# A new order of the local step, ScalarE's tables loaded by hand, and the last queries of a unit normalised on VectorE

**Profile.** How to read it: one execution, slowest core, us unless ns; L and a number is a source line. 1 busy time by engine, 2 the same in 40 slices (tenths; PEclk the granted TensorE clock), 3 DMA queues, 4 the chain that set the end, 5 groups by cost and what they waited for, 6 DMA issues and landing times.

```text
span 494.6 us, 9616 instructions; the slowest of 8 cores (483.2 to 494.6 us)
## 1 busy us (share of the span) xinstructions
PE 371.4 (75%) x3608; PEld 261.8 (53%) x3608; DVE 303.0 (61%) x825; ACT 234.7 (47%) x449; POOL 196.1 (40%) x226
## 2 busy tenths in 40 slices
PE   1985993993759696876797879796779696977574
PEld 0874582682235564643465556564456465654463
DVE  2485463744839485638684949484958485939402
ACT  1241622440336565444555656466556645655431
POOL 0033000243526364525453646363636463636211
PEclk9987597897658889697797979789988979989857
DMA  5264597000020105010100050106010601020100
GB/s 168 55 168 122 165 245 238 6 1 1 0 64 1 44 1 172 1 28 2 42 26 19 4 200 1 44 2 219 2 42 3 220 1 44 1 66 1 43 3 8
DMA packets 19481, 30.63 MB, mean 62 GB/s; under 512 B 6624, under 2 KB 13931, under 8 KB 18667
## 3 DMA queue, kind: packets, MB, share of 16 engines
q1 hardware_dynamic: 19435, 30.01, 20.5%
HBM read 22.04 MB, written 0.10 MB: 45 GB/s over the span
## 4 chain that ended last, share of the span: by engine, by line
issue 32%; POOL 25%; PE 13%; DVE 5%; ACT 0%; POOLq 0%; DVEq 0%; ACTq 0%
POOL heads L1535 12%; POOL heads L1543 5%; PE bank L1074 5%; POOL probs L1549 4%; PE bank L1142 2%; PE bank L1055 2%; POOL lnr L1564 1%; PE bank L1149 1%; PE bank L1157 1%; DVE row_top L1402 1%; DVE probs L1408 1%; PE bank L1069 1%; DVE rowsum L1412 1%; DVE xn L1431 1%; PE bank L1134 1%
## 5 line engine op out<-in xcount | busy, mean ns | idle before, releaser
L1037 PE MATMUL bank<-wqkv,xs 128*128 128x512 f32 x108 | 76.4, 825 | 14.1 <-ACT xs L1243 11.8
L1535 POOL TENSOR_TENSOR heads<-kept,turned 128x512 f32<-128x512 f32 x54 | 68.1, 1272 | 27.3 <-DVE turned L1357 27.3
L1543 POOL TENSOR_TENSOR heads<-heads,factor 128x512 f32<-128x512 f32 x54 | 55.2, 1044 | 57.8 <-DVE factor L1394 57.8
L1549 POOL TENSOR_TENSOR probs<-probs,rowinv 128x512 f32<-128x512 f32 x22 | 22.6, 1043 | 86.6 <-DVE rowinv L1415 86.6
L1248 ACT ACTIVATE squares<-bank 128x512 f32<-128x512 f32 x54 | 32.0, 598 | 36.4 <-PE bank L1037 36.4
L1402 DVE TENSOR_REDUCE row_top<-bank 128x8 f32<-128x512 f32 x22 | 15.2, 692 | 54.1 <-PE bank L1074 54.1
L1351 DVE TENSOR_TENSOR kept<-bank,cos_l 128x512 f32<-128x512 f32 x54 | 37.0, 686 | 15.5 <-ACT squares L1248 15.5
L1037 PEld LDWEIGHTS bank<-wqkv,xs 128*128 128x128 f32 x108 | 23.4, 252 | 34.9 <-ACT xs L1243 15.4
L1055 PE MATMUL bank<-ident,heads 128*128 128x128 f32 x216 | 33.9, 293 | 5.1 <-POOL heads L1543 4.8
L1357 DVE TENSOR_TENSOR turned<-bank,sin_l 128x512 f32<-128x512 f32 x54 | 36.8, 681 | 0.0
L1043 PE MATMUL bank<-wqkv,xs 128*128 128x512 f32 x56 | 31.9, 654 | 6.1 <-DVE turned L1357 6.1
(11 more groups left out here) (191 smaller groups left out, 782.1 us busy)
## 6 DMA issues: line engine op xcount, KB each, us to landing
wqkv<-in_L_ffn_Wqkv SPq DMA_DIRECT2D x6, 1536.0 KB, 7.8
v_win<-v_raw SPq DMA_DIRECT2D x21, 256.0 KB, 3.1
v_win<-v_raw SPq DMA_DIRECT2D x18, 128.0 KB, 3.0
w<-in_L_ffn_W SPq DMA_DIRECT2D x6, 341.0 KB, 8.0
w_ew<-in_L_ffn_ew SPq DMA_DIRECT2D x2, 512.0 KB, 4.9
w<-in_L_ffn_W SPq DMA_DIRECT2D x2, 384.0 KB
s_wk<-in_L_xattn_W_K SPq DMA_DIRECT2D x1, 512.0 KB, 8.5
s_wq<-in_L_xattn_W_Q SPq DMA_DIRECT2D x1, 512.0 KB, 9.2
```

The source lines that it names most:

```text
L1037: pe.matmul(QK[p % 2][:], xs[:, 0:P], wqkv[:, layer % 2, first:first + 512], start=True, stop=True).then_inc(qk_out, 1)
L1535: pool.tensor_tensor(heads[:, p, :], kept[:, p, :], turned[:, p, :], ALU.add).then_inc(joined, 1)
L1543: pool.tensor_tensor(h, h, r, ALU.mult).then_inc(normed, 1)
L1549: pool.tensor_tensor(p, p, r, ALU.mult).then_inc(probs_done, 1)
```

**Starting point.**

| | before |
|---|---|
| median of 3 runs | 494.74 us |
| lowest, highest | 490.44, 497.52 us |
| profiled execution, its own time | 496.39 us |
| profiled execution, span of the slowest core | 494.6 us |
| spans of the 8 cores | 483.2 to 494.6 us |
| granted TensorE clock of the 8 cores | 0.843 to 0.868 |
| PE, DVE, ACT, POOL busy (share of the span) | 371.4 (75%), 303.0 (61%), 234.7 (47%), 196.1 (40%) us |
| first and last `xs` shift of the local layers | start at 121.1 and 442.2 us |

**Reference program.**

```python
def shift_tokens(t):                       # second half of the columns comes from the row before
    a, s = jnp.split(t, 2, -1)
    s = jnp.pad(s, ((0, 0), (1, 0), (0, 0)))[:, :-1]
    return jnp.concatenate([a, s], -1)

def attn_layer(x, Wqkv, qs, ksc, Wo):      # 16 heads of 64, window 32
    q, k, v = (sh(q), sh(k), sh(v))        # of x @ Wqkv
    q = l2norm(q) * qs
    k = l2norm(k) * ksc
    q = q * cos * scale + rotate_half(q) * sin * scale
    k = k * cos * inv + rotate_half(k) * sin * inv
    out = local_attention(q, k, v)         # each window of 32 sees itself and the window before; softmax
    return out.transpose(0, 2, 1, 3).reshape(b, n, INNER) @ Wo

def ffn_layer(x, g, bln, W1, b1, W2, b2):  # 128 -> 2 x 341 -> 128
    xn = (x - mu) / jnp.sqrt(var + 1e-05) * g + bln
    a, gate = jnp.split(xn @ W1 + b1, 2, -1)
    return a * jax.nn.gelu(gate, approximate=False) @ W2 + b2

x = x + tanh(g_xattn[0]) * wide_cross_attention(layernorm(x), ctx)      # 8 heads of 128
x = x + tanh(g_ffn[0]) * mixture_of_experts(layernorm(x))               # 8 experts, top 2, and a shared one
x = x + tanh(g_xattn[1]) * narrow_cross_attention(layernorm(x), ctx)    # 16 heads of 8
y = layernorm(x)
for i in range(6):
    y = attn_layer(shift_tokens(y), Wqkv[i], q_scale[i], k_scale[i], Wo[i]) + y
    y = ffn_layer(shift_tokens(y), ln_g[i], ln_b[i], W1[i], b1[i], W2[i], b2[i]) + y
return x + tanh(g_ffn[1]) * y
```

**Patch.** Seven things are done at once. (1) PE turns the rows of the unit after next, and ScalarE shifts them, at the end of a step instead of at the start of the following one; on PE that is ahead of the last scores of `next`. (2) ScalarE's function tables are loaded by explicit instructions; the tiny gelu that used to bring its table in is gone, and the exponential's table is loaded at the end of a step. (3) The first exponential of a unit with two groups comes after the last two head copies instead of before them. (4) GpSimd's last product with the norms (part 3, queries of heads 8 to 15) moves to VectorE, with a semaphore of its own. (5) Two small `tensor_scalar` operations of the norm chain become `scalar_tensor_tensor` with a tile of constants. (6) The two halves of GpSimd's `add_bias` are taken apart and stand earlier in a step. (7) Tables are loaded by hand in the mixture of experts and in the first block as well.

```diff
--- before.py
+++ after.py
@@ -74,6 +74,7 @@
 WHOLES = counted(lambda u: u[2] == WHOLE)
 CHUNKS_OF = lambda u: (2, 0, 3, 1) if u[2] == WHOLE else (2, 3)
 PIECES = counted(lambda u: len(CHUNKS_OF(u)))
+NORMS = counted(lambda u: 3 if u[2] == WHOLE else 2)
 HALVES_OF = lambda u: len(CHUNKS_OF(u)) // 2
 HALVES = counted(HALVES_OF)
 BLOCKS_OF = lambda u: () if u[2] != WHOLE else (1,) if u[3] else (0, 1)
@@ -518,14 +519,18 @@
 
     @block.scalar
     def _(act):
+        act.preload_act_table_set("sigmoid_and_others")
         act.wait_ge(route_out, 1)
         act.activation(prob[:].rearrange("p t e -> p (t e)"), ROUTER[:, 0:TILES * E], ACT.Sigmoid).then_inc(routed, 1)
+        act.preload_act_table_set("gelu_and_others")
         for c in range(E):
             act.wait_ge(hid_out, c + 1)
             act.activation(hT[:, c, :], HB[c % 4][:, 0:WINDOW], ACT.Gelu).then_inc(read_by_act, 1)
+        act.preload_act_table_set("silu_and_others")
         for c in range(HS):
             act.wait_ge(hid_out, E + c + 1)
             act.activation(gT[:, c, :], HB[c][:, 0:WINDOW], ACT.Silu).then_inc(read_by_act, 1)
+        act.preload_act_table_set("exp_and_others")
         after.scalar(act)
 
     @block.vector
@@ -901,9 +906,10 @@
     midb = sbuf("midb", [P, D])
     st = sbuf("st", [P, 6])
     mv = sbuf("mv", [P, 2, 2])
-    first_use = sbuf("first_use", [P, WHOLES[-1]])
     lnr = sbuf("lnr", [P, 2, 2])
     minus_half = sbuf("minus_half", [P, 1])
+    floor = sbuf("floor", [P, HEADS])
+    magic = sbuf("magic", [P, HEADS], I32)
     xn = sbuf("xn", [P, D])
     xnT = sbuf("xnT", [P, P])
     gel = sbuf("gel", [P, FC, P])
@@ -923,8 +929,8 @@
     squared, head_copied, exp_done, prob_copied = (
         sem(n) for n in ("squared", "head_copied", "exp_done", "prob_copied"))
     root_step = sem("root_step")
-    normed, keys_kept, mid_done, xn_done, hidden_done, x_done = (
-        sem(n) for n in ("normed", "keys_kept", "mid_done", "xn_done", "hidden_done", "x_done"))
+    normed, normed_last, keys_kept, mid_done, xn_done, hidden_done, x_done = (
+        sem(n) for n in ("normed", "normed_last", "keys_kept", "mid_done", "xn_done", "hidden_done", "x_done"))
     summed, inverted = sem("summed"), sem("inverted")
     rotated, max_step, shifted = (sem(n) for n in ("rotated", "max_step", "shifted"))
     ln_step, ln_root, midb_done, tables_done, bias_ready = (
@@ -978,6 +984,8 @@
         for buffer in (xs, kT, qT, aT):
             pool.memzero(buffer[:]).then_inc(setup_done, 1)
         pool.memset(minus_half[:], -0.5).then_inc(setup_done, 1)
+        pool.memset(floor[:], -1e-24).then_inc(setup_done, 1)
+        pool.memset(magic[:], 0x5F3759DF - (1 << 30)).then_inc(setup_done, 1)
 
     beside.scalar, beside.gpsimd = set_up, set_zeros
     layer_norm(mem, "ln4", x_in, x_all, bank, ident, None, beside, valid[:], small_loaded)
@@ -1044,7 +1052,10 @@
                       start=True, stop=True).then_inc(v_out, 1)
 
         def transpose_heads(n, p):
-            pe.wait_ge(normed, PIECES[n] + p + 1)
+            if p == 3:
+                pe.wait_ge(normed_last, WHOLES[n] + 1)
+            else:
+                pe.wait_ge(normed, NORMS[n] + p + 1)
             if p < 2:
 
                 need(pe, prob_copied, GROUPS[n] - (p == 0 and n > 0 and both_blocks(n - 1)))
@@ -1161,7 +1172,6 @@
 
         def step(this, next):
             if keys(next):
-                transpose_x(next)
                 project_qk(next, 0)
                 project_qk(next, 1)
             if whole(this):
@@ -1200,12 +1210,15 @@
                 down(this, 0)
                 down(this, 1)
                 down(this, 2)
+            if keys(next + 1):
+                transpose_x(next + 1)
             if whole(next):
                 scores(next, GROUPS_OF(UNITS[next]) - 1)
 
         pe.wait_ge(wo_loaded, 16)
         pe.wait_ge(w2_loaded, 16 * FC)
         pe.wait_ge(band_ready, 1)
+        transpose_x(0)
         for s in range(-1, len(UNITS)):
             step(s, s + 1)
 
@@ -1282,10 +1295,6 @@
             act.activation(xnT[:], MX[0][:, 0:P], ACT.Identity, scale=ln_scale[:, layer:layer + 1],
                            bias=ln_shift[:, layer:layer + 1]).then_inc(xn_copied, 1)
 
-        def load_gelu(n):
-
-            act.activation(first_use[:, WHOLES[n]:WHOLES[n] + 1], valid[:, 0:1], ACT.Gelu)
-
         def gelu(j):
             layer = UNITS[j][0]
             act.wait_ge(gate_out, WHOLES[j] + 1)
@@ -1295,8 +1304,6 @@
                                bias=bias1[0:ROWS[c], layer, 1, c:c + 1]).then_inc(gelu_done, 1)
 
         def step(this, next):
-            if keys(next):
-                shift_x(next)
             if both_blocks(this):
                 exp(this, 1)
             elif whole(this):
@@ -1316,7 +1323,7 @@
             if whole(next):
                 square(next, 3)
             if whole(this):
-                load_gelu(this)
+                act.preload_act_table_set("gelu_and_others")
             if keys(next):
                 keep_keys(next)
                 copy_values(next, 0)
@@ -1326,14 +1333,19 @@
             if whole(this):
                 copy_normed(this)
                 gelu(this)
-            if both_blocks(next):
-                exp(next, 0)
             if whole(next):
                 copy_head(next, 2)
                 copy_head(next, 3)
+            if keys(next + 1):
+                shift_x(next + 1)
+            if whole(this):
+                act.preload_act_table_set("exp_and_others")
+            if both_blocks(next):
+                exp(next, 0)
 
         act.wait_ge(small_loaded, 16 * N_SMALL)
-        act.wait_ge(setup_done, 5)
+        act.wait_ge(setup_done, 7)
+        shift_x(0)
         for s in range(-1, len(UNITS)):
             step(s, s + 1)
 
@@ -1366,7 +1378,7 @@
             if p % 2 == 1:
                 minus_a = factor[:, p // 2, 0, :]
                 dve.wait_ge(root_step, base + 2)
-                dve.tensor_scalar(minus_a, minus_a, -1.0, -1e-24, ALU.mult, ALU.min).then_inc(root_step, 1)
+                dve.scalar_tensor_tensor(minus_a, minus_a, -1.0, floor[:], ALU.mult, ALU.min).then_inc(root_step, 1)
 
         def root(n, half, k):
 
@@ -1377,11 +1389,10 @@
             base = NF * (HALVES[n] + half)
             minus_a, y, t = factor[:, half, 0, :], factor[:, half, 1, :], factor[:, half, 2, :]
             if k == 0:
-                need(dve, normed, min(PIECES[n - 1] + 2 * half + 2, PIECES[n]) if n else 0)
+                need(dve, normed, NORMS[n])
             dve.wait_ge(root_step, base + 3 + k)
             if k == 0:
-                ins = dve.tensor_scalar(y.bitcast(I32), minus_a.bitcast(I32), -0.5, float(0x5F3759DF - (1 << 30)),
-                                        ALU.mult, ALU.add)
+                ins = dve.scalar_tensor_tensor(y.bitcast(I32), minus_a.bitcast(I32), -0.5, magic[:], ALU.mult, ALU.add)
             elif k in (1, 4):
                 ins = dve.tensor_tensor(t, y, y, ALU.mult)
             elif k in (2, 5):
@@ -1393,6 +1404,13 @@
             else:
                 ins = dve.scalar_tensor_tensor(y, t, 80.0, y, ALU.add, ALU.mult)
             ins.then_inc(root_step, 1)
+
+        def normalise_last(n):
+
+            dve.wait_ge(root_step, NF * (HALVES[n] + 2))
+            dve.wait_ge(joined, PIECES[n] + 4)
+            r = factor[:, 1, 1, 8:16].unsqueeze(2).broadcast_to([P, 8, HD])
+            dve.tensor_tensor(by_head(heads[:, 3, :]), by_head(heads[:, 3, :]), r, ALU.mult).then_inc(normed_last, 1)
 
         def by_window(ap):
             return ap.rearrange("p (u k) -> p u k", k=SEEN)
@@ -1500,6 +1518,7 @@
             if whole(next):
                 for k in range(3, 8):
                     root(next, 1, k)
+                normalise_last(next)
             if both_blocks(next):
                 row_max(next, 0)
                 subtract_max(next, 0)
@@ -1509,7 +1528,7 @@
                 hidden(this, 2)
                 new_x(this)
 
-        dve.wait_ge(setup_done, 5)
+        dve.wait_ge(setup_done, 7)
         dve.wait_ge(small_loaded, 16 * N_SMALL)
         for s in range(-1, len(UNITS)):
             step(s, s + 1)
@@ -1548,11 +1567,13 @@
             p = probs[:, g, :].rearrange("p (u k) -> p u k", k=SEEN)
             pool.tensor_tensor(p, p, r, ALU.mult).then_inc(probs_done, 1)
 
-        def add_bias(i):
+        def set_bias(i):
             layer, t = UNITS[i][0:2]
             need(pool, x_done, WHOLES[i])
             pool.tensor_tensor(midb[:], bias2[:, layer], valid[:, t:t + 1].broadcast_to([P, D]), ALU.mult)\
                 .then_inc(bias_ready, 1)
+
+        def add_mid(i):
             pool.wait_ge(bias_ready, WHOLES[i] + 1)
             pool.wait_ge(mid_done, WHOLES[i] + 1)
             pool.tensor_tensor(midb[:], midb[:], mid[:, WHOLES[i] % 2, :], ALU.add).then_inc(midb_done, 1)
@@ -1566,6 +1587,8 @@
         def step(this, next):
             for g in groups(this) if whole(this) else ():
```

(6 more changed lines are left out.)

**After the run.** Change in run time: -3.8%.

The changed kernel took 475.0 us (median of 4 runs, 473.14 to 480.14) against 494.32 us for the kernel before, measured beside it: ratio 0.9622, 95% interval 0.9531 to 0.9712. Some executions of every kernel fall into a slower state, at a lower clock on one die or both; the ratios compare the fast executions alone, while the medians are of all. Timed again beside the last two experiments, in a set of runs of its own, it took 480.01 us, ratio 0.9746 (0.9648 to 0.9843). The profiled execution had a span of 471.9 us on its slowest core, and the eight cores 463.5 to 471.9 us (483.2 to 494.6 us before).

The account below looks back on a forecast made before the run. The local layers were taken as a chain of dependent steps with no engine full. Gains of 13.5, 4.5, 7.7 and about 2 us sum to 27.7 off 494.7, or 467; allowing for clock, 469 us, between 458 and 480.

Parts of the forecast that it names:

- The main cause: Seam of two-group steps: ScalarE's table load and exponential precede the last head copies; moved, copies come about 1.9 us earlier.
- The step with two groups: Local layers: earlier scores and x turned under them keep 1.5 us in each of 9 steps, 13.5 us.
- The step with one group: Local layers: the 1.28 us table load between x and the squares goes; about 0.9 us for 5 steps, 4.5 us.
- The small operation: L1369, 799 ns: three-operand form should take about 180; 0.55 us gained in each of 14 units, 7.7 us.
- VectorE's product: 128x512 product moved to VectorE: about 0.7 us; slower case has it delay x in 13 steps, 498 us, chance 0.02.
- Tables loaded ahead in the earlier blocks: Blocks ahead of the local layers: loading function tables ahead gives about 2 us.
- x turned early: Local layers: x turned and shifted under the scores, so projections follow directly and 1.2 us between the two goes.
- The clock: TensorE: a busier PE may be granted less clock, so the forecast is 469 us instead of 467.

Follow-up runs that it names:

- the last two experiments: The changed kernel undone except for the exponential's move and the tables loaded, 471.55 us; and the changed kernel with one more unneeded product on PE, 469.07 us.

**Why the total was right, and which steps of the prediction were not.**

The prediction said 469 us, between 458 and 480, and faster than 494.7 us; the kernel took 475.0 us, 3.8% less than before. The main cause is the one that it named first. That the time fell inside the range is in part luck: the sum took off 27.7 us and 19.7 came, one term of 7.7 us gave nothing, and the largest term was set too low. In what follows the seam is the stretch from the end of one step's new rows of x, the new x, to the first rotation (`kept`) of the next unit, and a step is the time from one new x to the next.

**The main cause.** Before the change, ScalarE loaded the exponential's table (1.28 us) and ran an exponential (0.63 us) ahead of the last two head copies of a unit with two groups of scores, so that PE stood 2.3 us before the scores. The change moves both behind the copies. With nothing but this move, and the tables loaded by hand that go with it, the kernel took 471.6 us, and the fully changed kernel on the same chip 480.0 us. The mean step fell from 24.84 us before to 22.49 us with the move alone, and to 23.42 us with the whole change. The parts overlap, though: with everything but this move the kernel took 483.0 us, still 11.6 us under the kernel before. The tables loaded by hand were never timed without the move, so their share of the gain is not separated; in the steps with two groups the trace shows the move itself, with the last row maximum 1.7 us behind the new x where it was 3.5 us.

**The step with two groups: right, its size was low.** The prediction kept 1.5 us for each of 9 steps, since VectorE's chain from the row maximum would move only by what the scores gain. The row maximum did move, from 3.3 us behind the new x to 1.8 us (core 1 of either kernel). But the first rotation moved further, from 7.1 to 4.9 us, 2.2 us. The other 0.7 us go with TensorE's clock: before, PE had stood in front of the scores and again in front of the projections, and in 10 of 14 units of core 1 the first four projection instructions ran in 3.4 to 3.8 us; after, in 11 of 14 they took 1.98 us. With the move alone x comes as late behind the scores as before, the projections take 1.98 us, and the rotation follows the row maximum by 3.1 us, where before it was 3.8 us. Over the eight cores the mean step with two groups fell from 25.5 to 23.5 us, 1.9 us, and to 22.6 us with the move alone.

**The step with one group: right for the move alone, not for the change.** The table load between x and the squares was priced at 0.9 us a step. With the move alone such a step went from 23.1 to 22.3 us at full clock, and the 0.9 us came. With the whole change it only went to 22.65 us at full clock, and the mean over the cores from 23.4 to 23.2 us, since 13 of 24 such steps lost clock. The row maximum in turn came later, at 1.8 us behind the new x instead of 1.3. Each of two parts does this by itself. With x turned early and the work of VectorE and GpSimd as it was, PE turns x before it runs the scores: row maximum at 1.7 us, step 22.64 us. With x turned late and VectorE's and GpSimd's work changed, the last head copy ends 0.2 us behind the new x instead of 0.25 us ahead of it (core 1): row maximum at 1.8 us, step 22.64 us. Why the two do not add up stays open.

**The small operation: failed.** The prediction read 799 ns at the first small operation of the norm chain, where equals take 175, as the price of its form, and took 0.55 us in each of 14 units off, 7.7 us. As a three-operand form it takes 689 ns in the mean. The time is not in the form but in GpSimd. The timeline of the kernel after, with GpSimd's join of heads running and without:

```profile
358.79 1.27 POOL L1554 TENSOR_TENSOR heads<-kept,turned 128x512 f32<-128x512 f32 x1 [0.23 <-DVE turned L1369]
...
359.33 0.75 DVE L1381 SCALAR_TENSOR_TENSOR factor<-factor,floor 128x16 f32<-128x16 f32 x1
...
366.71 1.27 POOL L1554 TENSOR_TENSOR heads<-kept,turned 128x512 f32<-128x512 f32 x1 [0.20 <-DVE turned L1369]
...
368.11 0.17 DVE L1381 SCALAR_TENSOR_TENSOR factor<-factor,floor 128x16 f32<-128x16 f32 x1
```

The first one ends at 360.08, as GpSimd's product ends at 360.06; the second finds GpSimd idle since 367.98 and takes 0.17 us. The first use in a unit, the one that was priced, took 0.75 or 0.76 us in 14 of 14 units after and 0.75 or 0.76 us in 14 of 14 before. This term gave nothing. The form of the kernel before, which reads one tensor, waited as long. The Trainium skill has the rule in "SBUF — State Buffer", section "Who interferes with whom": a VectorE instruction with two inputs in SBUF contends with a GpSimd instruction that reads SBUF, and whoever comes second waits for the other to finish. The trace agrees for the three-operand form: 0.75 us, ending 0.02 us behind GpSimd's product, against 0.17 us.

**VectorE's product: failed as a cost.** It was feared to delay the new x by 0.7 us a step. It takes 0.69 us, but lies in time that VectorE would have waited for PE. With it back on GpSimd steps at full clock are as long, 22.72 against 22.75 us, and the kernel took 480.3 us, ratio 0.9698, between the 0.9622 and 0.9746 of the changed kernel's two timings. Whether it brings a microsecond or two stays open.

**Tables loaded ahead in the earlier blocks: not seen.** They were given about 2 us. The first shift of x in the local layers started at 117.9 us before, as a mean of the eight cores, and at 115.8 to 119.5 us in the eight profiles of kernels that load these tables by hand. The changed kernel alone has 116.3 and 118.1 us in its two profiles, so a gain of 2 us cannot be told.

**x turned early: not the gain that it was taken for.** The prediction counted 1.2 us that vanish between scores and projections. They do vanish from PE's timeline, but nothing needed the projections so early: the squares wait for ScalarE's exponentials. With x turned late again the first rotation is 4.9 us behind the new x as well, and the kernel took 469.7 us, where the two kernels timed beside it that turn x early and have the exponential behind the copies took 479.3 and 480.3 us.

**The clock: the wrong sign and the wrong place.** The prediction took 2 us off its gain for a busier PE that is granted less. The granted clock of the eight cores rose, from 0.843 to 0.868 before to 0.861 to 0.893. What was seen besides is that PE loses the clock behind a place where it has stood. Before, that was at the seam: the first four projection instructions ran under a mean clock of 0.95 in 53 of 88 stretches on the eight cores, the attention products in 3. After, it was 0 and 54: the early projections turned one pause into another, 1.65 us ahead of the probabilities, and the attention products that follow often run at 0.50. One extra product of no use in that pause brought the attention products to 0 of 88 and the kernel from 480.0 to 469.1 us on one chip. So of what the moved exponential gives, the change gives about 8 us back (480.0 against 471.6 us with the move alone). That it is the clock rests on the extra product, on x turned late (6 of 88 slowed, 469.7 us) and on the granted clock beside them; why 54 to 57 of the 88 are hit and the others are not was not found.

**What to carry to other kernels.**

Look in every engine's list for work that the seam between two steps does not need, a table load above all, and put it behind what the other engines wait for; then ask which chain sets the seam now, and move nothing else ahead of it. Work that starts earlier than anything needs it only moves a wait. Here the moved wait of TensorE held nothing up by itself, and still the matmuls behind it ran slower, so compare the durations of untouched matmuls before and after. A small operation that takes four times as long as its equals should be laid beside the other engines' timelines before its form is blamed.

**What the runs showed of the hardware.**

- A pause of 1.6 us on TensorE was followed, three microseconds later and with PE at work between, by 3.6 us at a granted clock of 0.50; with a product of 1.0 us in the pause, which left 0.8 us of it, the clock stayed at 1.00. The attention products kept PE busy for 30.9 us in the profiled execution of the changed kernel, 25.8 us before, and 25.3 us with the extra product. The Trainium skill, "TensorE: Matmul & The Clock Gate", Part 1, says that activity is what releases the throttle; the runs agree in that, since the kernel with more work on PE had the higher clock (0.895 to 0.923 on its cores, against 0.812 to 0.885).
- VectorE and GpSimd wait for each other in both directions. VectorE's 128x16 operation takes 0.17 us alone and 0.75 us beside GpSimd's product; GpSimd's 128x512 product took 1.04 us before and 1.55 us when it started 0.05 us after VectorE's product, while VectorE's took its usual 0.69 us:

```profile
371.27 0.69 DVE L1413 TENSOR_TENSOR heads<-heads,factor 128x512 f32<-128x512 f32 x1
371.32 1.55 POOL L1562 TENSOR_TENSOR heads<-heads,factor 128x512 f32<-128x512 f32 x1 [1.02 <-DVE factor L1405]
```

- A table load costs its 1.28 us and hardly more: in the kernel with the exponential put first again, the load started at 352.24, 0.01 us behind the activation ahead of it, and the exponential at 353.54, 0.02 us after the load's end. The Trainium skill, "ScalarE: Activation LUTs", section "What ACT_TABLE_LOAD costs", adds a drain of about 1380 ns to each switch; in this trace none is seen on either side of the load, and the measured 1.3 us decides.
